# A four-layer graph network on one core: node factors in pairs, roots on ScalarE, and a new order of the attention's maxima

## The diff under test

Layer 0 nodes: angles, sines and factors are made for two chunks at once, in tiles twice as wide, at the odd chunk of a pair; on GpSimd the order of a step becomes deviation, factors, attribute, angles. Layer 1 nodes: ScalarE takes the square roots, VectorE the reciprocals, and GpSimd's power and one product go. Attention: two of the maxima run ahead of the first rise and two behind the second join; the split is done with a bit mask in four operations in place of seven, two behind each rise.

```diff
 # layer 0 nodes (th, rn, ab, sn, cs, at, cf become [P, 2 * T])
-            def sines(c, r, k, parts):
+            def sines(p, h, k, r):
...
-            node_pipeline(a, ((0, copy_turned), (5, normalise)) + (((1, sines),) if l == 0 else ()))
+            node_pipeline(a, ((0, copy_turned), (1, pairs(sines)), (5, normalise)))
...
-                v.wait_ge(cf_ok, NCF * (c + 1))
+                v.wait_ge(cf_ok, NCF * (RN // 2 * k + r // 2 + 1))
...
+            def angles(p, h, k, r):
+                pool.wait_ge(sc_ok, due(2 * (p - 1)))
+                fence(pool)
+                for b in range(2):
+                    pool.wait_ge(a_in[r - 1 + b], 16 * (k + 1))
+                    fence(pool)
+                    pool.tensor_tensor(th[h][:, b * T:(b + 1) * T], ar[r - 1 + b][:, :, 0], turns[:, bass.ds((2 * p + b) * T, T)], ALU.mult).then_inc(an_ok, 1)
+                pool.wait_ge(an_ok, NAN * p + 2)
...
+            def factors(p, h, k, r):
+                pool.wait_ge(y_ok, due(2 * T * (p - 1)))
+                fence(pool)
+                pool.wait_ge(sc_ok, 2 * p + 2)
+                fence(pool)
+                pool.tensor_tensor(at[h][:], cs[h][:], wt("attr")[:, bass.ds(2 * p * T, 2 * T)], ALU.mult).then_inc(cf_ok, 1)
+                pool.tensor_tensor(cf[h][:], sn[h][:], share[:, bass.ds(2 * p * T, 2 * T)], ALU.mult).then_inc(cf_ok, 1)
...
-            node_pipeline(pool, ((2, factors), (3, deviation), (1, attribute)) + (((0, angles),) if l == 0 else ()))
+            node_pipeline(pool, ((3, deviation), (1, pairs(factors)), (1, attribute), (0, pairs(angles))))
 # layer 1 nodes
+            def deviation(p, h, k, r):
+                a.wait_ge(ve_ok, 4 * (p + 1))
+                a.wait_ge(ln_ok, due(2 * (p - 1)))
+                a.activation(sd[h][:], vq[h][:], ACT.Sqrt).then_inc(sd_ok, 1)
+
+            node_pipeline(a, ((3, pairs(deviation)), (0, copy_turned), (5, normalise)))
...
+            def inverse(p, h, k, r):
+                v.wait_ge(sd_ok, p + 1)
...
+                v.reciprocal(rs[h][:], sd[h][:]).then_inc(rs_ok, 1)
+
+            node_pipeline(v, ((2, sums), (3, pairs(inverse)), (2, moments), (2, pairs(join))))
...
-                pool.tensor_tensor(rs[h][:], vq[h][:], wt("mhalfn")[:, 0:6 * T].rearrange("p (a t) -> p a t", a=3), ALU.pow).then_inc(rs_ok, 1)
-                pool.wait_ge(rs_ok, 2 * p + 1)
...
-                pool.tensor_tensor(root[:], vq[h][:, 0], rs[h][:, 0], ALU.mult).then_inc(rs_ok, 1)
 # attention
+            def split_first(i, r, k, parts):
...
+                v.tensor_tensor(three[u][:, :, 0, :].bitcast(I32), att[r][:].bitcast(I32), high[:], ALU.bitwise_and).then_inc(split_ok, 1)
+                v.wait_ge(split_ok, 4 * i + 1)
+                v.tensor_tensor(rest[:], att[r][:], three[u][:, :, 0, :], ALU.subtract).then_inc(split_ok, 1)
...
+            def split_rest(i, r, k, parts):
...
-            long_pipeline(v, ((6, biggest), (7, weighted), (4, largest(0)), (9, rise(0)), (4, largest(1)), (9, join(0)),
-                              (9, rise(1)), (4, largest(2)), (9, join(1)), (4, largest(3)), (4, once), (1, split)))
+            long_pipeline(v, ((6, biggest), (7, weighted), (4, largest(0)), (4, largest(1)), (9, rise(0)), (1, split_first), (9, join(0)),
+                              (9, rise(1)), (1, split_rest), (9, join(1)), (4, largest(2)), (4, largest(3)), (4, once)))
```

More of the change, by code:

```diff
@@ L649, in node_phase_0 @@
         xtb = each(2, sb, "xtb", [P, B])
-        th = each(2, sb, "th", [P, T])
-        rn = sb("rn", [P, T])
+        th = each(2, sb, "th", [P, 2 * T])
+        rn = sb("rn", [P, 2 * T])
         turns = sb("turns", [P, (NC + 1) * T])
         share = sb("share", [P, (NC + 1) * T])
-        ab = sb("ab", [P, T])
-        sn = each(2, sb, "sn", [P, T])
-        cs = each(2, sb, "cs", [P, T])
+        ab = sb("ab", [P, 2 * T])
+        sn = each(2, sb, "sn", [P, 2 * T])
+        cs = each(2, sb, "cs", [P, 2 * T])
         quarter = sb("quarter", [P, 1])
-        at = each(2, sb, "at", [P, T])
-        cf = each(2, sb, "cf", [P, T])
+        at = each(2, sb, "at", [P, 2 * T])
+        cf = each(2, sb, "cf", [P, 2 * T])
         y = each(4, sb, "y", [P, T, D])
@@ L689, in node_phase_0 @@
         turn = sem("turn")
-        NAN = 4
+        NAN = 5
         NCF = 2
@@ L695, in fence, with pairs, g @@
             eng.sem_inc(turn, 1)
+        def pairs(f):
+            def g(c, r, k, parts):
+                if r % 2 == 1:
+                    f(RN // 2 * k + r // 2, r // 2 % 2, k, r)
+            return g
         @block.sync
@@ L764, in copy_turned @@
                 a.activation(xtb[u][:], ptb[u][:], ACT.Copy).then_inc(xt_ok, 1)
-            def sines(c, r, k, parts):
[L767 to L774, removed]
+            def sines(p, h, k, r):
+                a.wait_ge(an_ok, NAN * (p + 1))
+                a.wait_ge(cf_ok, due(NCF * (p - 1)))
+                a.wait_ge(sc_ok, 2 * p)
+                a.activation(ab[:], th[h][:], ACT.Abs).then_inc(ab_ok, 1)
+                a.activation(sn[h][:], th[h][:], ACT.Sin, scale=6.2831845).then_inc(sc_ok, 1)
+                a.wait_ge(ab_ok, p + 1)
+                a.activation(cs[h][:], ab[:], ACT.Sin, scale=-6.2831845, bias=quarter[:]).then_inc(sc_ok, 1)
             def normalise(c, r, k, parts):
@@ L800, in skips @@
                 v.wait_ge(k_ps, c + 1)
-                v.wait_ge(cf_ok, NCF * (c + 1))
+                v.wait_ge(cf_ok, NCF * (RN // 2 * k + r // 2 + 1))
                 v.wait_ge(xn_ok, due(T * (c - 3)))
                 for t in range(T):
-                    by = at[u][:, t:t + 1] if l == 0 else xr[r][:, t, D:XW]
+                    by = at[r // 2 % 2][:, r % 2 * T + t:r % 2 * T + t + 1]
                     v.scalar_tensor_tensor(y[r % 4][:, t, :], pk[u][:, t, 0:D], by, xr[r][:, t, 0:D], ALU.mult, ALU.add).then_inc(sk_ok, 1)
@@ L810, in sums @@
                     v.wait_ge(sk_ok, T * c + t + 1)
-                    v.scalar_tensor_tensor(y[r % 4][:, t, :], ar[r][:, t, 1:XW], cf[u][:, t:t + 1], y[r % 4][:, t, :], ALU.mult, ALU.add).then_inc(y_ok, 1)
+                    v.scalar_tensor_tensor(y[r % 4][:, t, :], ar[r][:, t, 1:XW], cf[r // 2 % 2][:, r % 2 * T + t:r % 2 * T + t + 1], y[r % 4][:, t, :], ALU.mult, ALU.add).then_inc(y_ok, 1)
             def moments(c, r, k, parts):
@@ L831, in _ @@
         def _(pool):
-            def angles(c, r, k, parts):
-                u = r % 2
+            def angles(p, h, k, r):
[7 more added lines that the diff above has]
+                fence(pool)
+                pool.tensor_scalar(rn[:], th[h][:], MAGIC, -MAGIC, ALU.add, ALU.add).then_inc(an_ok, 1)
+                pool.wait_ge(an_ok, NAN * p + 3)
+                fence(pool)
+                pool.tensor_tensor(th[h][:], th[h][:], rn[:], ALU.subtract).then_inc(an_ok, 1)
+                pool.wait_ge(an_ok, NAN * p + 4)
+                fence(pool)
+                pool.tensor_scalar(th[h][:], th[h][:], -0.4999999, 0.4999999, ALU.max, ALU.min).then_inc(an_ok, 1)
@@ L835, in angles, with attribute @@
+            def factors(p, h, k, r):
+                pool.wait_ge(y_ok, due(2 * T * (p - 1)))
+                fence(pool)
+                pool.wait_ge(sc_ok, 2 * p + 2)
+                fence(pool)
+                pool.tensor_tensor(at[h][:], cs[h][:], wt("attr")[:, bass.ds(2 * p * T, 2 * T)], ALU.mult).then_inc(cf_ok, 1)
+                pool.tensor_tensor(cf[h][:], sn[h][:], share[:, bass.ds(2 * p * T, 2 * T)], ALU.mult).then_inc(cf_ok, 1)
+            def attribute(c, r, k, parts):
                 pool.wait_ge(x_in[r], 16 * (k + 1))
@@ L836, in angles @@
                 fence(pool)
[L837 to L859, removed]
@@ L861, in attribute @@
-            def attribute(c, r, k, parts):
                 pool.wait_ge(stored[r], 16 * k)
@@ L915, in node_phase_1 @@
         rs = each(2, sb, "rs", [P, 3, 2 * T])
-        root = sb("root", [P, 2 * T])
+        sd = each(2, sb, "sd", [P, 3, 2 * T])
         nr = each(2, sb, "nr", [P, 2 * T])
@@ L933, in node_phase_1 @@
         ve_ok = sem("ve_ok")
+        sd_ok = sem("sd_ok")
         rs_ok = sem("rs_ok")
@@ L1027, in normalise @@
                 n = (r % 2) * T
-                a.wait_ge(rs_ok, 2 * (RN // 2 * k + r // 2) + 1)
+                a.wait_ge(rs_ok, RN // 2 * k + r // 2 + 1)
                 a.wait_ge(nr_ok, RN // 2 * k + r // 2 + 1)
@@ L1032, in normalise @@
                     a.activation(xn[r][:, t, 0:D], y[r % R][:, t, :], ACT.Identity, bias=nr[v][:, n + t:n + t + 1], scale=rs[v][:, 0, n + t:n + t + 1]).then_inc(xn_ok, 1)
-            node_pipeline(a, ((0, copy_turned), (5, normalise)))
+            def deviation(p, h, k, r):
[3 more added lines that the diff above has]
+            node_pipeline(a, ((3, pairs(deviation)), (0, copy_turned), (5, normalise)))
         @block.vector
@@ L1095, in join @@
                 v.wait_ge(ve_ok, 4 * p + 4)
-            node_pipeline(v, ((2, sums), (2, moments), (2, pairs(join))))
```

(38 more changed lines are left out.)

## The computation

```python
# layer 0, per node: sums over edges (agg), then a rotation between skip and sum
angle = 0.1 * (ms @ W3) * node_attr * (1.0 / np.sqrt(MUL0 + MUL1))
cos, sin = (jnp.cos(angle), jnp.sin(angle))
y = cos * sc + sin * conv
x = _layernorm(x + y, axis=-1)
# layer 1, per node
res_s = sc_s + alpha * out_s
res_v = sc_v + alpha[:, :, None] * out_v
x = _layernorm(x + res, axis=-1)       # layer 2 needs two more roots of its own norm of x
# layer 2, attention over the edges that share a destination
amax = jax.ops.segment_max(a, edge_dst, num_segments=n)
a = jnp.exp(a - amax[edge_dst])
a = a / (jax.ops.segment_sum(a, edge_dst, num_segments=n)[edge_dst] + 1e-12)
ns = jax.ops.segment_sum(vs * a[..., None], edge_dst, num_segments=n)
nv = jax.ops.segment_sum(vv * a[..., None, None], edge_dst, num_segments=n)
```

## Where the time went without the edit

| What | Value |
|---|---|
| Median of 3 runs | 5931.22 us (5923.86 to 5938.03) |
| Profiled execution, its own time | 5937.92 us |
| Its span in the trace | 5936.1 us |
| Busy over the span | PE 86%, PEld 67%, DVE 71%, ACT 53%, POOL 67% |

### Profiler output for the unedited kernel

How to read it: one execution, slowest core, us unless ns; L and a number is a source line. 1 busy time by engine, 2 the same in 40 slices (tenths; PEclk the granted TensorE clock), 3 DMA queues, 4 the chain that set the end, 5 groups by cost and what they waited for, 6 DMA issues and landing times. The chain is left out here.

```text
span 5936.1 us, 127057 instructions
## 1 busy us (share of the span) xinstructions
PE 5110.7 (86%) x29532; PEld 3952.1 (67%) x29580; DVE 4231.4 (71%) x14434; ACT 3128.5 (53%) x6748; POOL 3978.3 (67%) x4641
## 2 busy tenths in 40 slices
PE   8889887877999788699998888859999989999676
PEld 6556566774655588667766666648888867777665
DVE  3577667774544377778877777648888878777788
ACT  5433336663444366545554443337777764444788
POOL 8687776665888688877733554556666658887444
PEclk9898897787999899899998777779999999999999
DMA  8567776663666666445543333223333325544775
GB/s 313 149 120 119 119 127 201 209 210 94 133 127 133 142 227 227 158 152 171 168 154 81 91 87 90 78 80 113 110 110 112 113 90 87 87 86 71 240 249 208
DMA packets 547950, 836.59 MB, mean 141 GB/s; under 512 B 200219, under 2 KB 298611, under 8 KB 544435
## 3 DMA queue, kind: packets, MB, share of 16 engines
q1 hardware_dynamic: 397235, 666.53, 35.7%
q0 software_dynamic: 150528, 167.91, 16.4%
HBM read 463.62 MB, written 369.33 MB: 140 GB/s over the span
## 5 line engine op out<-in xcount | busy, mean ns | idle before, releaser
L424 POOL DMA_INDIRECT agg<-summed,cidx x392 | 636.9, 1625 | 216.7 <-issue 109.1
L1294 POOL DMA_INDIRECT xg<-x,gidx x588 | 607.5, 1033 | 208.5 <-issue 167.2
L509 DVE TENSOR_TENSOR pr<-pf,ws 128x512 f32<-128x512 f32 x196 | 135.4, 691 | 481.4 <-ACT ws L552 248.3
L1305 POOL DMA_INDIRECT agg<-summed,cidx x196 | 315.8, 1611 | 81.7 <-issue 63.9
L1959 POOL DMA_INDIRECT agg<-new_a,cidx_a x196 | 193.8, 989 | 237.3 <-DVE new_a L2048 182.4
L1953 POOL DMA_INDIRECT old_a<-agg,cidx_a x196 | 188.3, 961 | 244.3 <-DMA agg<-new_a,cidx_a 108.2
L1473 ACT ACTIVATE ob<-po 128x416 f32<-128x416 f32 (+1 forms) x392 | 197.7, 504 | 292.5 <-PE po L1551 156.7
L629 PEld LDWEIGHTS pc<-ob,same 128*128 128x128 f32 x1960 | 278.3, 193 | 81.7 <-issue 76.8
L629 PE MATMUL pc<-ob,same 128*128 128x161 f32 x1960 | 302.2, 310 | 4.0 <-ACT summed L565 4.0
L607 PE MATMUL ph<-hs,wsb 64*128 64x512 f32 x392 | 238.8, 691 | 75.9 <-ACT ws L552 75.9
L1537 PE MATMUL ph<-esT,wsb 128*128 128x512 f32 x588 | 302.0, 595 | 2.2 <-DMA trow<-in_src_r 2.2
(11 more groups left out here) (365 smaller groups left out, 17738.0 us busy)
## 6 DMA issues: line engine op xcount, KB each, us to landing
ar_n<-agg SPq DMA_DIRECT2D x194, 322.0 KB, 4.1
agg<-zero SPq DMA_DIRECT2D x50, 768.0 KB
ar_n<-agg SPq DMA_DIRECT2D x97, 384.0 KB, 3.4
agg<-zero SPq DMA_DIRECT2D x50, 704.0 KB
ar_n<-agg SPq DMA_DIRECT2D x97, 352.0 KB, 3.3
agg<-zero_h SPq DMA_DIRECT2D x25, 1288.0 KB
agg<-zero SPq DMA_DIRECT2D x50, 644.0 KB
x<-xn_n SPq DMA_DIRECT2D x97, 324.0 KB, 2.3
```

The lines of the kernel that those rows point to most:

```text
L424: pool.indirect_dma_start(agg, bass.IndirectOffsetOnAxis(ap=cidx[r][:, t:t + 1], axis=0), summed[u][:, t, :], None, compute_op=ALU.add).th ...
L1294: pool.indirect_dma_start(xg[s][r][:, t, 0:XR], None, x, bass.IndirectOffsetOnAxis(ap=gidx[s][r][:, t:t + 1], axis=0)).then_inc(gathered[r ...
L1305: pool.indirect_dma_start(agg, bass.IndirectOffsetOnAxis(ap=cidx[r][:, t:t + 1], axis=0), summed[u][:, t, :], None, compute_op=ALU.add).th ...
```

## On the chip

The kernel now needs 0.74% more time.

The changed kernel takes 5975.13 us (median of 5 runs, 5962.03 to 5978.07), the kernel before 5926.55 us over the five runs taken in all (5923.86 to 5938.03). The ratio is 1.0074, with a 95% interval of 1.006 to 1.0089: the change makes the kernel slower by 0.7%.

The account below looks back on a forecast made before the run. Bounds: GpSimd and VectorE taking turns in layer 0, VectorE and TensorE in layer 1, the gather-rise-join-scatter loop in attention. 105 - 48 - 36 = +21 us, a little lowered: 5947 us, range 5905 to 5987.

Parts of the forecast that it names:

- the three terms of the sum: Whole kernel: layer 0 nodes +105 us, layer 1 nodes -48 us, attention -36 us, together +21 us.
- the first: Layer 0 nodes: engines taking turns once per pair cost about 105 us over 49 pairs.
- the two gains: Layer 1 nodes about -48 us without GpSimd's power; attention about -36 us with the second maximum moved.
- this loop: Layer 0 nodes: deviation, factors, VectorE chunk, next deviation, attribute and angles in turn, 11.4 us a pair against 9.2.
- The first step that failed: Layer 1 nodes: without the power, VectorE, TensorE and waits for ScalarE limit; 7.8 us a pair, about -48 us.
- The second size that was off: Attention: second maximum ahead of the rise lets scatters start about 0.7 us sooner, about -36 us over 49 blocks.
- the discount: Whole kernel: the +21 us sum a little lowered, as GpSimd may overlap more, giving 5947 us.
- The forecast's way to a faster kernel: Layer 0 turns cost only 1.3 us a pair, layer 1 falls to 7.7 us: 5903 us; chance of faster 0.25.

## Afterwards

### Why the prediction was right in its direction and too low in its time

The prediction was 5947 us (5905 to 5987) with slower as the likeliest; 5975.13 us was measured. Against the kernel before, the rise was 48.6 us where about 16 was forecast: of the three terms of the sum, the first was right, and the two gains came out too small.

**The main cause, forecast and shown.** The layer 0 nodes lose 103 us (11.33 us a pair of chunks against 9.22) because GpSimd now makes the deviation (the inverse root of a chunk's variance) of the chunk before ahead of the pair's factors. Once in a pair GpSimd waits for VectorE to join the moments of the first chunk, 3.98 us in the mean; that chunk's deviation, the next pair's angles, the second chunk's deviation and the factors follow in its list, and VectorE's next sums wait for these factors, 3.58 us in the mean. So the two engines take turns. The forecast had just this loop, at 11.4 us a pair and 105 us. The same order put into the old code, without any pairing, took a chunk from 4.61 to 6.72 us and the kernel up by 202 us. In the changed kernel, factors moved ahead gave a pair of 9.72 us; factors and angles moved ahead gave 7.88 us and a kernel of 5807.47 us, 120 us below the kernel before. So it is the order that loses, twice over, and not the pairing. With the old layer 0 code, the rest of the change was a gain (ratio 0.9879).

**The first step that failed: layer 1 was to give 48 us and gave 28.** The step took the power of 4.16 us off GpSimd, named VectorE, TensorE and the waits for ScalarE as the next limits, and came to 7.8 us a pair. Measured were 8.23. What it left out is that GpSimd's freed time moves its product of 1.25 us into VectorE's join of the statistics. Before, the join began when GpSimd had just ended the power, and an instruction of it was held by the product in 13 of 49 pairs; after, in 40 of 49. Its first instruction stretched from 186 to 1054 ns (median), and the join from 2.09 to 2.51 us in the mean. With the product cut to 8 of 160 columns, the instruction fell to 188 ns, the join to 1.79 us, the pair to 7.47 us and the kernel by about 39 us; TensorE, which had waited for VectorE's sums, was then busy for 299.91 of 300 us. The Trainium skill, page "SBUF — State Buffer", section "Who interferes with whom", says that a VectorE instruction with two inputs in SBUF contends with a GpSimd instruction that reads SBUF. By that rule the trace agrees: those held have two such inputs, and VectorE's statistics of 128x96 with one take 242 ns in the median both beside the product and apart from it.

**The second size that was off: the attention was to give 36 us and gave 25.** The step was that join starts 0.7 us sooner with the second of the four maxima ahead of the rise. A block gathers rows, raises the maxima (rise), merges (join) and scatters the rows back. Over 35 blocks of each trace (3240 to 3780 us), from the start of the rise to that of join the mean fell from 1.45 to 0.85 us, 0.60 us. From the first gather to the rise it grew from 4.35 to 4.52 us, and what lies behind (join to the first scatter 2.31 and 2.32 us, then to the last 4.11 and 4.08) hardly changed. That is 0.45 us a block there; over the whole stage a block lost 0.51 us. A block of the changed kernel in the timeline:

```profile
3548.89 1.00 POOL L1962 DMA_INDIRECT old_a<-agg,cidx_a  x1 [2.23 <-DMA agg<-new_a,cidx_a]
...
3550.03 1.23 DVE L2004 TENSOR_REDUCE top_a<-pm_a 128x8 f32<-128x1024 f32 x1 [0.48 <-PE pm_a L2140]
...
3553.42 0.17 DVE L2042 TENSOR_TENSOR new_a<-old_a 128x16 f32<-128x16 f32 x1 [2.16 <-DMA old_a<-agg,cidx_a]
...
3554.28 0.51 DVE L2057 TENSOR_TENSOR kept_a<-old_a,share_a 128x336 f32<-128x336 f32 x1
...
3556.60 1.13 POOL L1968 DMA_INDIRECT agg<-new_a,cidx_a  x1 [2.92 <-DVE new_a L2060]
```

The second maximum (3550.03) ends 2.16 us before the rise, as forecast. Why the gathered rows come 0.17 us later was not tried.

**The third: the discount.** The three terms came to 21 us more than the kernel before; this was lowered to 16 because GpSimd might overlap more. It did not: the deviation waits for VectorE's join, and nothing behind it in GpSimd's list can run ahead of it. The forecast's way to a faster kernel, that the turns would cost only 1.3 us a pair as the angles finish beside VectorE's chunk, fell with it: they cost 2.11 us, and in the pair shown the angles were still running (until 1106.68) when VectorE's second join had ended (1106.46).

### What to carry to other kernels

When engines run lists in order, follow each list around the loop before counting what work is saved: if engine A's next item waits for an item that stands on B behind one that waits for A's last, the two take turns, and the kernel can get slower with less work. Put what an engine alone can prepare (angles, factors) ahead of what waits for the other; here one line of order moved the kernel from 5975 to 5807 us. And when an engine is relieved, ask what it will now run beside: of the 4.16 us a pair saved on GpSimd only 0.56 us reached the pair, and the hold of VectorE by GpSimd's product costs 0.76 us a pair.

### What the runs showed of the hardware that was not expected

VectorE's small two-input instructions are held while GpSimd's product runs in layer 1: 184 ns at least and 1091 ns at most for the same 128x16 difference, and in four pieces of about 0.45 us each, four instructions held 0.42 to 0.45 us in place of one held 1.05 us. Splitting the product did not shorten the join (2.62 us in the median, 2.63 with one product). The overlap alone does not decide it: in the layer 0 nodes of the kernel before, VectorE's sums of 128x160 with two inputs in SBUF take 373 to 381 ns in all 392 instances, though the trace has GpSimd's power of 128x4 beside 248 of them (1.04 us from 1108.97, sums from 1109.37). The Trainium skill, page "SBUF — State Buffer", section "SBUF: two separate sides", says that of a VectorE instruction with two inputs in SBUF and a GpSimd instruction that reads SBUF, the one that starts first gets the shared ports for the whole instruction. For these sums beside the power the measurement shows no such lock. GpSimd's copy of 128x4 does lengthen beside the same sums: 347 ns in the median beside them (85 instances) and 186 ns apart from them (13).
